# Attention with a feed-forward block: resident x tiles first, loads ahead of squares, weights and norms moved

**Profile.** The page is one execution under the profiler, slowest core; times in us unless marked ns, Lnnn a source line. Parts: engine busy times, 40 slices in busy tenths (PEclk is TensorE's granted clock), DMA queues, the critical chain, the costliest instruction groups (busy, mean ns, idle before and its releaser), DMA issues. The chain is left out here.

```text
span 2790.1 us, 53158 instructions; the slowest of 8 cores (2768.3 to 2790.1 us)
## 1 busy us (share of the span) xinstructions
PE 2448.7 (88%) x17032; PEld 1133.1 (41%) x17032; DVE 983.5 (35%) x2279; ACT 2268.7 (81%) x1964; POOL 407.0 (15%) x405
## 2 busy tenths in 40 slices
PE   5888888999999999999999989998999888855777
PEld 2333333444343434343444444444444445432333
DVE  3562423242434233424333323332333200015663
ACT  3437867989898989898999999999999999974444
POOL 1120111010011011101110011101110000015653
PEclk9999989999999999999999999999999999986999
DMA  7965476322332233113332442233223100022211
GB/s 199 265 198 116 111 166 152 103 100 80 125 84 100 80 114 96 62 69 107 101 124 80 137 99 92 83 130 84 92 86 116 35 5 5 5 66 93 91 61 61
DMA packets 79211, 277.19 MB, mean 99 GB/s; under 512 B 24564, under 2 KB 26868, under 8 KB 57718
## 3 DMA queue, kind: packets, MB, share of 16 engines
q1 hardware_dynamic: 48246, 223.26, 23.1%
q0 software_dynamic: 30720, 50.54, 9.8%
HBM read 256.80 MB, written 46.34 MB: 109 GB/s over the span
## 5 line engine op out<-in xcount | busy, mean ns | idle before, releaser
L986 ACT ACTIVATE pt_sb<-ps_s,mhat_sb 128x1024 bf16<-128x1024 f32 (+1 forms) x1643 | 2058.5, 1325 | 216.7 <-PE ps_s L837 213.7
L854 PE MATMUL ps_x<-pt_sb,v_sb 64*65 64x512 bf16 x4096 | 1160.0, 382 | 5.0 <-DVE ctxT L1007 4.0
L854 PE MATMUL ps_y<-pt_sb,v_sb 64*65 64x512 bf16 x4096 | 1159.9, 382 | 4.1 <-DVE ctxT L1007 4.0
L837 PE MATMUL ps_s<-qd,kd 64*128 64x512 bf16 x4096 | 948.3, 377 | 139.9 <-ACT pt_sb L986 136.7
L837 PEld LDWEIGHTS ps_s<-qd,kd 64*128 64x128 bf16 x4096 | 338.3, 94 | 533.2 <-issue 331.1
L854 PEld LDWEIGHTS ps_x<-pt_sb,v_sb 64*65 64x65 bf16 x4096 | 397.8, 107 | 209.8 <-issue 105.8
L854 PEld LDWEIGHTS ps_y<-pt_sb,v_sb 64*65 64x65 bf16 x4096 | 397.7, 107 | 197.6 <-issue 100.9
L791 POOL TENSOR_TENSOR ksq<-kpre 128x512 bf16<-128x512 bf16 x112 | 115.6, 1037 | 1305.6 <-PE ps_j L906 660.1
L1029 DVE TENSOR_SCALAR kpre<-ps_j,bk_sb 128x512 bf16<-128x512 f32 x112 | 84.0, 750 | 553.4 <-PE ps_j L879 553.4
L879 PE MATMUL ps_j<-xb,wk_sb 128*128 128x512 bf16 x896 | 235.5, 386 | 41.1 <-DMA xb<-x_t 31.4
L1005 DVE COPY ctxT<-ps_x 65x512 f32<-65x512 f32 x64 | 43.9, 686 | 383.3 <-PE ps_x L854 246.5
(11 more groups left out here) (143 smaller groups left out, 1555.2 us busy)
## 6 DMA issues: line engine op xcount, KB each, us to landing
xb<-xT_spill SPq DMA_DIRECT2D x96, 1024.0 KB, 5.6
xf<-x_t SPq DMA_DIRECT2D x32, 1024.0 KB, 10.5
cs_sb<-cs SPq DMA_DIRECT2D x128, 256.0 KB, 2.8
xb<-x_t POOLq DMA_DIRECT2D x16, 1024.0 KB, 12.9
xT_spill<-xb SPq DMA_DIRECT2D x16, 1024.0 KB, 7.9
v_sb<-v_spill SPq DMA_DIRECT2D x6, 2080.0 KB, 8.7
v_spill<-vsb POOLq DMA_DIRECT2D x16, 520.0 KB, 5.5
ctx_spill<-ctxn POOLq DMA_DIRECT2D x32, 256.0 KB, 2.8
```

The source lines that it names most:

```text
L837: pe.matmul(ps_s[:, bank * 512:(bank + 1) * 512], kd[hp % 2][h][row:row + 64, (w // 2) * 128:(w // 2 + 1) * 128], qd[hp % 2][h][row:row + ...
L854: r = pe.matmul((ps_x, ps_y)[half][0:65, :], v4[half * 64:half * 64 + 64, hp % 2, v_at(c), h * 65:h * 65 + 65], pt_sb[half * 64:half * 64 ...
L986: act.activation(pt_sb[:, (u % 15) * 512:(u % 15 + k) * 512], ps_s[:, (u % 5) * 512:(u % 5 + k) * 512], AF.Exp, bias=mhat_sb[:, hp:hp + 1] ...
```

**Old kernel.**

| what | measured |
|---|---|
| median of three runs | 2802.31 us (2791.27 to 2836.94) |
| the profiled execution | 2791.92 us |
| its span, slowest core (core 5) | 2790.1 us |
| spans of the eight cores | 2768.3 to 2790.1 us |
| TensorE matmul busy | 2448.7 us, 88% |
| ScalarE busy | 2268.7 us, 81% |
| VectorE busy | 983.5 us, 35% |
| GpSimd busy | 407.0 us, 15% |
| x tiles of the first pass (GpSimd's queue) | 16 loads, 12.9 us to landing in the median |

**Task.**

```python
x = L0_attn_hidden_states                       # (2, 8192, 1024) float32
q, k, v = x @ Wq + bq, x @ Wk + bk, x @ Wv + bv # 16 heads of 64
q = q * cos + rotate_half_interleaved(q) * sin  # the same for k
ctx = softmax(q @ k.T / sqrt(64)) @ v           # per head, over all 8192 keys
x = layernorm(x + ctx)
x_prev = shift_by_one_token(x)
xr = mu_r * x + (1 - mu_r) * x_prev
xk = mu_k * x + (1 - mu_k) * x_prev
x = layernorm(x + sigmoid(xr @ W_r) * (square(relu(xk @ W_k)) @ W_v))
```

**Patch.** In the first pass the order of the x tiles becomes 13, 14, 15, 12, 0, 1, ..., 11; the projection part leaves tiles 13 to 15 in the three buffers, so these are not loaded again. QB follows tile 15, side work starts in slot 0, and the boundary query moves from slots 0 and 5 to 30 and 38. GpSimd issues the load of a later tile ahead of the wait for a K square, not after the square. The weights of pair 1 for K and Q are loaded in the projection part, after tile 6. In the last tile of that part QB comes before the values, and the norms stand between their four groups. SyncE's wait for the spilled values moves from the start of the passes to the load of pass 2's values. The other edits give tiles, buffers and semaphore counts by place in the order.

```diff
+        first = [self.KT - 3, self.KT - 2, self.KT - 1, self.KT - 4] + list(range(self.KT - 4))
+        self.ORDER = [first] + [list(range(self.KT)) for _ in range(self.HP - 2)]
...
-        for kt in range(cfg.KT):
+        for p, kt in enumerate(cfg.ORDER[hp]):
             stream.append(("K", kt, 2))
...
-            if kt % 4 == 1 and kt > 4:
-                stream.append(("N", kt // 4 - 1, 1))
-        stream += [("QB", 0, 1), ("N", cfg.KT // 4 - 1, 1), ("QN", 0, 1), ("G1", 0, 1)]
+            if kt == cfg.KT - 1:
+                stream.append(("QB", 0, 1))
+            if p % 4 == 1 and p > 4:
+                stream.append(("N", p // 4 - 1, 1))
+        stream += [("N", cfg.KT // 4 - 1, 1), ("QN", 0, 1), ("G1", 0, 1)]
...
-    first = 5 if hp == 0 else 0
...
-        elif boundary and t >= ((0, 5) if hp == 0 else (30, 38))[2 - len(boundary)]:
+        elif boundary and t >= (30, 38)[2 - len(boundary)]:
...
+                    for dst, src in ((wk_sb, wk_d), (wq_sb, wq_d)):
+                        pool.dma_start(out=dst[1].rearrange("p (c m) -> p c m", m=128),
+                                       in_=src[:, 128:256].rearrange("(c p) m -> p c m", p=128)
+                                       ).then_inc(b_w[1], 16)
...
+            kt = KT - 1
+            pe.wait_ge(a_cast, 2 * (kt + 1))
+            kq_proj(n)
+            kq_proj(n + 1)
+            v_proj(kt, 0)
+            v_proj(kt, 1)
             k_norms(3)
...
+            v_proj(kt, 2)
+            q_norms()
+            v_proj(kt, 3)
...
         def _(sp):
-            for i in range(2):
-                sp.wait_ge(a_vsp[i], 64)
...
+                if hp == 2:
+                    for i in range(2):
+                        sp.wait_ge(a_vsp[i], 64)
...
             def load_x(n):
 
-                if n >= 3:
-                    pool.wait_ge(b_jfull, tile_used(n - 3))
-                    pool.wait_ge(b_spill[n % 3], 16 * (n // 3))
-                pool.dma_start(out=xb[n % 3][:, :], in_=x_t_d[n, :, :]).then_inc(b_xin0[n % 3], 16)
-
-            for n in range(3):
-                load_x(n)
+                pool.wait_ge(b_jfull, tile_used(n - 3))
+                pool.wait_ge(*spilled(n - 3))
+                pool.dma_start(out=xb[x_buf(n)][:, :], in_=x_t_d[x_tile(n), :, :]
+                               ).then_inc(b_xin0[x_buf(n)], 16)
+
...
-            load_w(1)
...
-                    n = hp * KT + i
                     if kind == "K":
+                        n = place(hp, i)
+                        p = n % KT
+                        if 3 <= n + 2 < KT:
+
+                            load_x(n + 2)
                         pre += 1
                         pool.wait_ge(b_pre, pre)
...
-                        if 3 <= n + 2 < KT:
-                            load_x(n + 2)
```

More of the change, by code:

```diff
@@ L1 @@
+import itertools
 import numpy as np
@@ L83, in side_work @@
             use = ("T", sums.pop(0)[1], 1)
-        elif boundary and t >= ((0, 5) if hp == 0 else (30, 38))[2 - len(boundary)]:
+        elif boundary and t >= (30, 38)[2 - len(boundary)]:
             use = boundary.pop(0)
-        elif stream and t >= first and done * (last - first) <= (t - first) * total:
+        elif stream and done * last <= t * total:
             use = stream.pop(0)
@@ L230, in build_program @@
     a_qz = sem("a_qz")
+    b_w = [sem(f"b_w{i}") for i in range(2)]
     CONST_N = 11
@@ L352, in _ @@
                                        ).then_inc(a_qsq, 1)
-                if kind == "K" and kt % 4 == 3:
-                    g = kt // 4
-                    pool.wait_ge(a_vfree, 4 * (kt + 1))
+                if kind == "QB" or (kind == "K" and kt % 4 == 3 and kt < KT - 1):
+                    g = kt // 4 if kind == "K" else KT // 4 - 1
+                    pool.wait_ge(a_vfree, 16 * (g + 1))
                     for b in range(2):
@@ L391, in k_norms, with v_proj, q_norms @@
                 r.then_inc(a_nfull, 1)
+            def v_proj(kt, c4):
+                m = 4 * kt + c4
+                if m >= 4:
+                    pe.wait_ge(a_vfree, m - 3)
+                for cc in range(NCC):
+                    r = pe.matmul(psa_v[c4][:, :],
+                                  xb[kt % 3][:, cc * 512 + c4 * 128:cc * 512 + c4 * 128 + 128],
+                                  wv_sb[0][:, cc * 512:(cc + 1) * 512],
+                                  start=(cc == 0), stop=(cc == NCC - 1))
+                r.then_inc(a_vfull, 1)
+            def q_norms():
+                pe.wait_ge(a_qsq, NQT + 1)
+                pe.wait_ge(a_nfree, 4)
+                for qt in range(NQT):
+                    pe.matmul(psa_n[0:32, :], sel_sb[:, qt, :], qsq[qt][:, :],
+                              start=(qt == 0), stop=False)
+                pe.matmul(psa_n[0:32, 0:1], sel_sb[:, NQT, :], qbsq[:, :], start=False, stop=True
+                          ).then_inc(a_nfull, 1)
             pe.wait_ge(a_const, 16 * 10)
@@ L395, in _ @@
             n = 0
-            for kt in range(KT):
+            for kt in range(KT - 1):
                 pe.wait_ge(a_cast, 2 * (kt + 1))
@@ L402, in _ @@
                 for c4 in range(4):
[L403 to L411, removed]
+                    v_proj(kt, c4)
                 if kt < NQT:
@@ L416, in _ @@
                     n += 1
-                if kt == KT - 1:
-                    kq_proj(n)
                 if kt % 4 == 1 and kt > 4:
                     k_norms(kt // 4 - 1)
-            k_norms(3)
[L423 to L429, removed]
+            kt = KT - 1
[4 more added lines that the diff above has]
+            v_proj(kt, 1)
+            k_norms(3)
+            v_proj(kt, 2)
+            q_norms()
+            v_proj(kt, 3)
             pe.wait_ge(a_nfree, 5)
@@ L537, in _ @@
                                    ).then_inc(a_nfree, 1)
+            kt = KT - 1
+            v_evict(kt, 0)
             rotate()
+            n += 1
+            v_evict(kt, 1)
             dve.wait_ge(a_nfull, 4)
@@ L542, in _ @@
             dve.reduce_max(nrm_sb[:, 5:6], nrm_sb[:, 0:4], axis=AX.X).then_inc(a_nfree, 1)
+            v_evict(kt, 2)
             dve.wait_ge(a_nfull, 5)
             dve.reduce_max(nrm_sb[:, 4:5], psa_n[0:32, :], axis=AX.X).then_inc(a_nfree, 1)
+            rotate()
+            v_evict(kt, 3)
             dve.wait_ge(a_nfull, 6)
@@ L568, in build_program @@
     vsb5 = [v.rearrange("p (b k h d) -> p b k h d", b=4, k=4, h=2) for v in vsb]
-    b_w = [sem(f"b_w{i}") for i in range(2)]
     b_xin = [sem(f"b_xin{i}") for i in range(3)]
@@ L641, in v_at, with x_tile, place, x_buf @@
         return (c % 4) * 16 + c // 4
-    def tiles_rotated(n):
-        return sum(1 + (m % KT < NQT) + (m % KT == KT - 1) for m in range(n + 1))
+    def x_tile(n):
+        return cfg.ORDER[n // KT][n % KT]
+    def place(hp, kt):
+        return hp * KT + cfg.ORDER[hp].index(kt)
+    def x_buf(n):
+        return (n + 1) % 3
     JUSE = {}
     AT = {}
+    ROTATED = [0] * ((HP - 1) * KT)
+    QSQ = {}
     uses = 0
@@ L657, in build_program, with projected, spilled @@
                 AT[hp, kind] = hp * UPH + SLOTS[hp][t]
+                if kind in ("K", "Q", "QB"):
+                    ROTATED[place(hp, KT - 1 if kind == "QB" else i)] += 1
+                if kind in ("Q", "QB"):
+                    QSQ[hp, kind, i] = len(QSQ) + 1
+    ROTATED = list(itertools.accumulate(ROTATED))
+    def projected(hp):
+        return max(JUSE[hp, kind, i] for p, kind, i in JUSE
+                   if p == hp and kind in ("K", "Q", "QB"))
     def x_landed(n):
-        first = 0 if n < KT else KT
-        return ((b_xin0 if n < KT else b_xin)[n % 3],
+        first = 3 if n < KT else KT
+        return ((b_xin0 if n < KT else b_xin)[x_buf(n)],
                 16 * sum(m % 3 == n % 3 for m in range(first, n + 1)))
+    def spilled(n):
+        return b_spill[x_buf(n)], 16 * (n // 3 + 1)
     def tile_used(n):
-        hp, kt = n // KT, n % KT
+        hp, kt = n // KT, x_tile(n)
         if kt == KT - 1:
@@ L677, in _ @@
         def _(sp):
-            for i in range(2):
-                sp.wait_ge(a_vsp[i], 64)
-            NT = (HP - 1) * KT
             def load(n):
@@ L685, in load @@
                     if n < KT + 3:
-                        sp.wait_ge(b_spill[n % 3], 16 * ((n - 3) // 3 + 1))
+                        sp.wait_ge(*spilled(n - 3))
                     if n < 2 * KT:
-                        sp.wait_ge(b_spill[n % KT % 3], 16 * (n % KT // 3 + 1))
-                    sp.dma_start(out=xb[n % 3][:, :], in_=xT_sp[n % KT, :, :]
-                                 ).then_inc(b_xin[n % 3], 16)
+                        sp.wait_ge(*spilled(place(0, x_tile(n))))
+                    sp.dma_start(out=xb[x_buf(n)][:, :], in_=xT_sp[x_tile(n), :, :]
+                                 ).then_inc(b_xin[x_buf(n)], 16)
                 if n >= 2:
-                    sp.wait_ge(b_rope, tiles_rotated(n - 2))
```

(51 more changed lines are left out.)

**Outcome.** Faster: a run takes 1.3% less time than it did.

The changed kernel takes 2758.93 us in the median of five executions (2753.88 to 3014.73; 2753.88 to 2758.93 us in the three that are compared), the kernel before beside it on the same chip 2796.24 us: a ratio of 0.9871, 95% interval 0.9841 to 0.99, or some 37 us less. The predicted 2764 us and its range hold the time.

A forecast was written before the change was run, and what follows sets the result against it. The prediction took TensorE, running the passes in order, to be held up by waits in the first pass. 35 us there plus 4 in the tail minus 3 for weights gave 36 us off: 2764 us, range 2742 to 2784 us.

The forecast's parts named there:

- each load comes 6 to 9 us earlier: First pass: x loads issued one K projection earlier, against waits of about 10 us each; 22 to 28 of 31.4 us back.
- the weights' wait of 8.6 us goes: Head of the first pass: TensorE's 8.6 us wait for pair 1's weights should vanish, since they are loaded early.
- clock term of 2 us: First pass: fewer waits raise TensorE's granted clock from 0.92; perhaps 4 us possible, 2 us counted.
- 35 us: First pass: the saving expected from x waits, weights' wait and clock together, about 35 us.
- tail's 4 us: End of the projection part: norms placed among the last values should save about 4 us.
- early weights' price of 3 us: Projection part: two more weight loads, at a DMA share of 0.93 with TensorE nearly always busy, cost 3 us.
- feared slower way: GpSimd's waits ahead of squares delay squares and bank releases; with late x tiles some 2830 us; over 2% slower: 0.02.

**Why the prediction was right, and where it was not.**

**The time was right, and the mechanism lacked its main half.** The change saves about 37 us (2796.24 to 2758.93 us). Its main cause is the place of the x load: it had stood behind a K square that GpSimd held for 26 to 29 us, until one of TensorE's norms freed its buffer, and TensorE then waited 31.4 us for three tiles on the slowest core. With only the load moved ahead of that wait the kernel takes 2762.82 us; with the whole change but the load put back, the three waits return (30.9 us on core 5) and one execution took 2785.15 us.

**The step that each load comes 6 to 9 us earlier, worth 22 to 28 of the 31.4 us, failed in its reason.** It took the load's delay to be a projection and a square. The three loads that mattered were delayed by 26.71 us and the like, by the wait ahead of the square. With eight square buffers in place of four, and the load still behind the square, all x waits are gone and the kernel takes 2755.98 us. So all 31.4 us came back. The trace of the kernel before had the row: GpSimd's square at 339.86 us behind 26.71 us of waiting, and the load right behind it.

GpSimd's program runs in order, and the load waited its turn behind a square that had no part in it: the load was issued 0.98 us after the start of the square (339.86 to 340.84 us). The Trainium skill, "TensorE: Matmul & The Clock Gate", section "Architectural detail: the array is 16× 32×32, not 1× 128×128", calls GpSimd's execution strict first in, first out for each of its Q7 processors. The order of square and load in this trace agrees; it doesn't tell those processors apart.

**The step that the weights' wait of 8.6 us goes was right.** With loads ahead in place, loading the weights early shortens the first pass from 299.1 to 289.2 us; the changed kernel with the weights put back into the pass waits 12.6 to 15.2 us for them on cores 0 to 3.

**The clock term of 2 us was too small.** On core 5 the first pass shrank from 336.0 to 286.2 us, 49.8 us, of which the three waits for x tiles and the one for weights are 40.0 us. Nearly all of the other 9.8 us are matmuls at a low clock. The rows are the whole first pass on core 5 before, the same after, and the stretch of one wait before (length; busy us of TensorE's matmuls, its weight loads, VectorE, ScalarE and GpSimd; TensorE's clock, DMA share, GB/s):

```profile
206.25:542.29 336.04, 285.05 (x1985) 119.45 (x1986) 103.11 (x245) 260.17 (x208) 37.95 (x49) 0.93 0.59 136
206.31:492.47 286.16, 275.51 (x2001) 118.41 (x2001) 102.81 (x245) 259.99 (x208) 36.42 (x45) 1.00 0.59 146
346.00:356.00 10.00, 3.81 (x16) 1.31 (x18) 0.00 (x0) 0.01 (x1) 0.00 (x0) 0.51 1.02 156
```

TensorE is busy 285.05 us before and 275.51 us after, 9.5 us less for the same work, at a granted clock of 0.93 and 1.00. Before, it stood still for an x tile from 341.56 to 352.19 us, and from 346 to 356 us the granted clock was 0.51, close to the lower of its two levels. By an estimate from the clock's record and the busy time at that level, the low clock cost 10.5 us before, 8.0 us at the four waits and 2.5 us at the head of the pass, and 0.9 us after. The Trainium skill, "TensorE: Matmul & The Clock Gate", section "HAM oscillation — how this bites in real kernels", describes waits for loads that bring TensorE's clock down again; the rows agree. The first pass came out 42.0 us shorter in the median where the prediction had 35 us.

**The tail's 4 us were mostly there, and a new wait took more.** From the last tile's K projection to the guard it is 14.9 us in the median in place of 17.8 us, on the six cores whose records of that projection are complete (core 5: 184.12 to 199.14 us, before 185.08 to 202.09). But the last spill of values is now issued after the last values, and the passes start only when its transfer has landed: TensorE's wait ahead of the first scores grew from 0.7 to 2.0 us to 5.0 to 7.6 us, and on every core GpSimd's first instruction of the passes starts 0.87 us behind the landing (204.13 us behind 203.27 us on core 5). With that spill issued in the passes the wait is 0.7 to 0.9 us. The prediction put this at nothing, and the passes begin 6.6 us later. The early weights' price of 3 us in the projection part can't be told from the differences between executions: at the old tail the guard's matmul is at 203.5 us without them and at 206.5 us with them, at the new tail at 201.8 and 201.1 us (medians, the latter of cores 0 to 3).

**So the sum fitted in part by luck: two errors cancelled.** The first pass gave 7 us more than the prediction had, and the passes began 6.6 us later where its tail and weights made them 1 us earlier, 6 us of that a wait not foreseen.

**The three resident tiles, named first in the change, are worth little in time.** Without them, with loads ahead and early weights and the old tail, the first pass takes 289.2 us against 287.0 us, and the kernel 2755.90 and 2757.73 us. They save DMA traffic that was not what TensorE waited for.

**The feared slower way did not come.** GpSimd's waits for a norm ahead of a square did grow, from 81.9 to 119.0 us on core 5, the longest from 29.0 to 66.8 us, but no load that TensorE wants at once stands behind them, and TensorE shows no wait for a square or an x tile in the pass.

**What to carry to other kernels.**

When TensorE waits for a load, read the queue of the engine that issues the load as well: what stood ahead of it, and for what that waited. A load that shares an in-order engine with arithmetic inherits every wait of that arithmetic; move the load ahead of it, or take the wait away with more buffers (either one was enough here). At the end of a part, put GpSimd's last DMA early or into the next part: here the next part started only when its transfer had landed. That took some 4 to 7 us off a wait, though no time off this kernel could be shown for it.

**What the runs showed of the hardware.**

In no run here did GpSimd begin the passes before its own last transfers of the projection part had landed, although none of its instructions in the passes waits for their data. In the changed kernel its first instruction of the passes starts 0.87 us after the second spill landed, on all eight cores, with landings from 203.27 to 210.08 us; with the weights put back into the pass it is 0.79 us on all eight. The other engines wait with it: TensorE's first scores come 1.1 us after the landing. The kernel before shows the same on the two cores where the spill landed after the guard (203.28 and 203.32 us on cores 5 and 6): they waited 2.0 and 1.8 us for the first scores, the other six 0.7 to 0.9 us. Whether the instructions that end a part ask for this or the chip does isn't shown.

A wait cost more than its length: 40.0 us of waits for x tiles and weights stood for 49.8 us of the first pass on core 5, and TensorE's matmuls in that pass took 285.1 us with the waits and 275.5 us without them, at a granted clock of 0.93 and 1.00.
